# Value weighing in runs of two pairs with the maxima behind them, and key parts made by GpSimd in the second cross attention

**Profile.** One profiled execution on the slowest core, in us unless ns is written; L12 is line 12 of the kernel. 1 busy time (PEld: TensorE's weight loads), 2 busy tenths in 40 slices (PEclk: granted clock), 3 DMA queues, 4 the chain that ended last, 5 costly groups with the idle time before them and its releaser, 6 DMA issues. The chain is left out here.

```text
span 2295.1 us, 76576 instructions
## 1 busy us (share of the span) xinstructions
PE 2113.2 (92%) x30372; PEld 1499.5 (65%) x30374; DVE 1566.4 (68%) x4611; ACT 1335.3 (58%) x2314; POOL 827.4 (36%) x697
## 2 busy tenths in 40 slices
PE   4999999999999999979977779999999999999699
PEld 2577767777777777659864347666667767666455
DVE  3777777777777766647744557777777777777567
ACT  2566666666666666632222247767777777777454
POOL 4555555555555555205520222222223223222100
PEclk7999999999999999989977879999999999999889
DMA  5755555555555555310000155445544554554100
GB/s 149 169 146 143 143 141 143 144 145 144 143 143 140 144 138 140 72 34 1 0 18 0 53 137 146 114 109 123 142 115 109 142 130 109 124 140 104 76 8 11
DMA packets 88404, 248.77 MB, mean 108 GB/s; under 512 B 17680, under 2 KB 20152, under 8 KB 87888
## 3 DMA queue, kind: packets, MB, share of 16 engines
q1 hardware_dynamic: 79504, 198.66, 36.0%
q10 hardware_dynamic: 8640, 46.08, 7.0%
HBM read 90.48 MB, written 0.92 MB: 40 GB/s over the span
## 5 line engine op out<-in xcount | busy, mean ns | idle before, releaser
L843 DVE CUSTOM_DVE_ANT_0 p_scratch<-p_row_ps,p_maskb 128x500 f32<-128x500 f32 x768 | 503.2, 674 | 244.4 <-issue 235.0
L845 DVE TENSOR_REDUCE p_mxp<-p_row_ps 128x1 f32<-128x500 f32 x768 | 496.4, 674 | 186.3 <-PE p_row_ps L565 184.3
L588 PEld LDWEIGHTS p_sT_ps<-p_qpack,p_kpack 128*128 128x128 bf16 (+1 forms) x6144 | 440.5, 100 | 223.8 <-issue 57.6
L565 PE MATMUL p_row_ps<-p_kpack,p_qpack 128*128 128x500 bf16 x1536 | 547.9, 381 | 34.6 <-DVE p_mxp L845 14.4
L588 PE MATMUL p_sT_ps<-p_qpack,p_kpack 128*128 128x112 bf16 (+1 forms) x6144 | 548.0, 213 | 14.5 <-ACT p_qpack L761 10.8
L729 ACT ACTIVATE p_pT<-p_sT_ps 128x896 f32<-128x896 f32 x512 | 468.9, 916 | 65.9 <-PE p_sT_ps L588 58.0
L471 POOL TENSOR_TENSOR p_kpart<-p_krest,p_zero 128x500 bf16<-128x500 f32 x192 | 197.0, 1026 | 643.0 <-DVE p_krest L868 642.8
L604 PE MATMUL p_pv_ps<-p_pT,p_vx 128*32 128x112 f32 (+1 forms) x12288 | 405.9, 263 | 8.4 <-issue 7.4
L604 PEld LDWEIGHTS p_pv_ps<-p_pT,p_vx 128*32 128x32 f32 (+1 forms) x12288 | 285.8, 109 | 50.7 <-issue 8.9
L584 PE MATMUL p_sT_ps<-p_pen,identb 128*128 128x448 bf16 (+2 forms) x1024 | 284.3, 306 | 13.2 <-ACT p_qpack L761 10.6
L731 ACT ACTIVATE p_pT<-p_sT_ps 128x448 f32<-128x448 f32 x512 | 278.1, 543 | 0.0
(11 more groups left out here) (239 smaller groups left out, 2327.6 us busy)
## 6 DMA issues: line engine op xcount, KB each, us to landing
p_kpack<-p_kpart SPq DMA_DIRECT2D x768, 187.5 KB, 6.3
x_ctxT<-in_ctxT ACTq DMA_DIRECT2D x60, 750.0 KB, 7.4
p_maskb<-in_mask SPq DMA_DIRECT2D x64, 328.1 KB
p_maskT<-in_maskT SPq DMA_DIRECT2D x32, 336.0 KB, 7.0
e_w<-in_w SPq DMA_DIRECT2D x2, 2048.0 KB
x_ctxT<-in_ctxT SPq DMA_DIRECT2D x2, 1500.0 KB
p_kpack<-p_ones SPq DMA_DIRECT2D x8, 375.0 KB
p_qstack<-p_kpack SPq DMA_DIRECT2D x24, 112.0 KB, 2.3
```

The lines of the kernel that those rows point to most:

```text
L565: pe.matmul(row_ps[:, (SB * t + k) % 2, 0:SW], qpack[:, s, t, :, :].rearrange("x h q -> x (h q)"), kpack[:, s, t, k * SW:(k + 1) * SW], st ...
L588: mm = pe.matmul(sT_ps[0:m, k, c:c + ROWS].rearrange("x (h q) -> x h q", q=T), kpack[:, s, t, j * KC:j * KC + m], qpack[:, s, t, :, 0:T], ...
L843: dve.tensor_tensor_reduce(scratch[:, turn, :], bank, maskb[:, s, k * SW:(k + 1) * SW].bitcast(F32), 1.0, -3.0e38, ALU.add, ALU.max, mxp[: ...
L845: dve.tensor_reduce(mxp[:, t, k:k + 1], bank, AX.X, ALU.max).then_inc(s_taken, 1)
```

**Timings so far.**

| | before |
|---|---|
| median of 3 runs | 2297.7 us (2290.66 to 2303.75) |
| profiled execution, its own time / span | 2297.11 us / 2295.1 us |
| TensorE matmul busy | 2113.2 us, 92% |
| TensorE weight load busy | 1499.5 us, 65% |
| VectorE busy | 1566.4 us, 68% |
| ScalarE busy | 1335.3 us, 58% |
| GpSimd busy | 827.4 us, 36% |
| mean granted clock | 0.958 of full |

**Task.**

```python
q, k, v = x @ Wq.T + bq, ctx @ Wk.T + bk, ctx @ Wv.T + bv    # 16 heads of 8
scores = einsum('bhqd,bhkd->bhqk', q * 8 ** -0.5, k)
scores = where(mask == 0, -1e9, scores)                      # first layer only
probs = softmax(scores, axis=-1)
out = einsum('bhqk,bhkd->bhqd', probs, v)                    # heads joined
return out @ Wo.T + bo
```

**Patch.** The weighing now does two pairs in a row, in the even steps, with the maxima behind it in steps 0 and 4; four probability buffers replace two (the two new ones lie in `HN` and `XN`). The gather sorts both heads of a pair at once, in matmuls half as wide, so that `normalise` works on 56 columns and writes the projection's input itself; the value bias goes through Wo once, at the start. The gather moves to step 7, the projection to step 0 of the batch after. In the unmasked attention ScalarE copies the keys out in f32, and GpSimd makes all three parts from the copy.

```diff
 def split_keys(b, s, packed):
     for u in range(SB):
+        if not masked:
+            pool.wait_ge(k0_ready, SB * b + u + 1)
...
+            pool.tensor_tensor(kpart[:, s, 0, cols], krest[:, u, :], zero[:, 0:1].to_broadcast([C, SW]), ALU.add).then_inc(kcast_ready, 1)
+            pool.wait_ge(kcast_ready, SB * b + u + 1)
+            pool.tensor_tensor(krest[:, u, :], krest[:, u, :], kpart[:, s, 0, cols], ALU.subtract).then_inc(krest_ready, 1)
         pool.wait_ge(krest_ready, SB * b + u + 1)
...
 def select(b):
     pe.wait_ge(pv_taken, 2 * b + 2)
     for what in range(2):
-        for t in range(PAIRS):
-            g = t // 2
-            mm = pe.matmul(m1_ps[32 * g:32 * g + 32, what * C:what * C + ROWS], res["gather"][:, what, t % 2, :], pv_sb[:, t // HALF, (t % HALF) * ROWS:(t % HALF + 1) * ROWS],
-                           start=(t % 2 == 0), stop=(t % 2 == 1))
+        for parity in range(2):
+            for h in range(2):
+                for g in range(HALF):
+                    t = 2 * g + parity
+                    c = t % HALF * ROWS + h * T
+                    mm = pe.matmul(m1_ps[32 * g:32 * g + 32, what * T:(what + 1) * T], res["gather"][:, what, parity, h, :], pv_sb[:, t // HALF, c:c + T],
+                                   start=(parity + h == 0), stop=(parity + h == 2))
...
 # TensorE, batch(i, s, first, last), step t
-        pe.wait_ge(krest_ready, SB * (b + 1) + 1)
+        pe.wait_ge(keys_taken, SB * (b + 1) + 1)
         keys(1 - s, 1)
...
+    if t == 7 and not first:
+        pe.wait_ge(v_ready, SB * b + 3)
+        select(b - 1)
     row_scores(i, s, t, 1, first)
...
-    if t >= 6:
-        weigh(b, s, t - 6, first)
-    elif not first:
-        weigh(b - 1, 1 - s, t + PAIRS - 6, False)
-    row_scores(i, s, t, 2, first)
+    if t % 2 == 0 and not first:
+        weigh(b - 1, 1 - s, t, b == 1)
+        weigh(b - 1, 1 - s, t + 1, b == 1)
     if t == 0 and not first:
...
         turn_maxima(b - 1, 1)
+    if t == 0 and b > 1:
...
+        project(b - 2)
     if t == 4:
...
         turn_maxima(b, 0)
+    row_scores(i, s, t, 2, first)
...
 # ScalarE: take_keys without a mask
+        act.activation(krest[:, u, :], m0_ps[:, 0:SW], ACT.Identity, bias=bias[:, 1:2]).then_inc(k0_ready, 1)
...
 # VectorE: normalise
-    dve.reciprocal(rrec[:, :], m1_ps[:, C:C + ROWS]).then_inc(recip_ready, 1)
+    dve.reciprocal(rrec[:, :], m1_ps[:, T:2 * T]).then_inc(recip_ready, 1)
     dve.wait_ge(recip_ready, b + 1)
-    dve.tensor_tensor(o_nrm[:, :], m1_ps[:, 0:ROWS], rrec[:, :], ALU.mult).then_inc(onrm_ready, 1)
+    dve.tensor_tensor(oT[:, :], m1_ps[:, 0:T], rrec[:, :], ALU.mult).then_inc(oT_ready, 1)
```

More of the change, by code:

```diff
@@ L223, in load_phase @@
         todo = [(res["XT"], ins["xT"]), (res["gates"], ins["gates"]), (res["ident"], ins["ident"]),
-                (res["headsel"], ins["headsel"]), (res["rmsw"], ins["rmsw"])]
+                (res["rmsw"], ins["rmsw"])]
         @block.sync
@@ L230, in _ @@
             sp.dma_start(qsel32[:, :, :], ins["qsel"]).then_inc(loaded, 16)
-            sp.dma_start(res["gather"][:, :, :, :], ins["gather"]).then_inc(loaded, 16)
+            sp.dma_start(res["gather"][:, :, :, :, :], ins["gather"]).then_inc(loaded, 16)
             sp.wait_ge(loaded, 16 * (len(todo) + 2))
@@ L253, in xattn_phase @@
 def xattn_phase(nc, res, w, now, mask, ph):
-    XN, UPD, B = res["XN"], res["UPD"], res["B"]
+    XN, HN, UPD, B = res["XN"], res["HN"], res["UPD"], res["B"]
     tokens = res["tokens"]
@@ L268, in xattn_phase @@
     THIRDS = PAIRS * SB
+    OUT = HALF * ROWS
     with ExitStack() as ctx:
@@ L287, in xattn_phase @@
         mpart = sb("mpart", [C, PAIRS, 2], BF16)
-        pT = sb("pT", [C, 2, KCH * ROWS])
+        pT2 = sb("pT", [C, 2, KCH * ROWS])
+        pT = [pT2[:, 0, :], pT2[:, 1, :], HN[:, 0:KCH * ROWS], XN[:, 0:KCH * ROWS]]
         pv_sb = sb("pv_sb", [C, 2, HALF * ROWS])
-        rrec = sb("rrec", [C, ROWS])
-        o_nrm = sb("o_nrm", [C, ROWS])
-        oTa = sb("oTa", [C, T])
+        rrec = sb("rrec", [C, T])
+        obias = sb("obias", [C, 1])
         oT = sb("oT", [C, T])
@@ L324, in xattn_phase @@
         k0_ready = sem("k0_ready")
+        kcast_ready = sem("kcast_ready")
         krest_ready = sem("krest_ready")
@@ L345, in xattn_phase @@
         recip_ready = sem("recip_ready")
-        onrm_ready = sem("onrm_ready")
-        oTa_ready = sem("oTa_ready")
+        bias_done = sem("bias_done")
+        obias_ready = sem("obias_ready")
         oT_ready = sem("oT_ready")
@@ L362, in xattn_phase @@
         SETUPS = 5 + masked
+        keys_taken = krest_ready if masked else k0_ready
         def query_bank(n):
@@ L464, in _, with split_keys @@
             pool.wait_ge(set_up, SETUPS)
-            def split_keys(b, s):
+            def split_keys(b, s, packed):
                 for u in range(SB):
                     cols = slice(u * SW, (u + 1) * SW)
+                    if not masked:
+                        pool.wait_ge(k0_ready, SB * b + u + 1)
+                        if u == 0 and packed is not None:
+                            for half in range(2):
+                                pool.wait_ge(kpack_dma[s][half], packed)
+                        pool.tensor_tensor(kpart[:, s, 0, cols], krest[:, u, :], zero[:, 0:1].to_broadcast([C, SW]), ALU.add).then_inc(kcast_ready, 1)
+                        pool.wait_ge(kcast_ready, SB * b + u + 1)
+                        pool.tensor_tensor(krest[:, u, :], krest[:, u, :], kpart[:, s, 0, cols], ALU.subtract).then_inc(krest_ready, 1)
                     pool.wait_ge(krest_ready, SB * b + u + 1)
@@ L497, in batch @@
                 if not last:
-                    split_keys(b + 1, 1 - s)
+                    split_keys(b + 1, 1 - s, None if first else 16 * SLOTS * (i + s))
                     if masked:
@@ L507, in _ @@
                 make_pen0(0)
-            split_keys(0, 0)
+            split_keys(0, 0, None)
             if masked:
@@ L541, in place_queries @@
                     x = qlive[:, p // 2, :] if masked else qstack[:, p // 2, b * T:(b + 1) * T]
-                    mm = pe.matmul(m1_ps[:, p * T:(p + 1) * T], res["qsel"][:, p % 2, :], x, start=True, stop=True)
+                    mm = pe.matmul(m0_ps[:, p * T:(p + 1) * T], res["qsel"][:, p % 2, :], x, start=True, stop=True)
                 mm.then_inc(qpack_done, 1)
@@ L603, in weigh @@
                     m = keys_of(j)
-                    mm = pe.matmul(pv_ps[32 * g:32 * g + 32, (t % HALF) * ROWS:(t % HALF + 1) * ROWS], vx[0:m, s, j, t, :], pT[0:m, t % 2, j * ROWS:(j + 1) * ROWS], start=(j < 4), stop=(j >= KCH - 4))
+                    mm = pe.matmul(pv_ps[32 * g:32 * g + 32, (t % HALF) * ROWS:(t % HALF + 1) * ROWS], vx[0:m, s, j, t, :], pT[t % 4][0:m, j * ROWS:(j + 1) * ROWS], start=(j < 4), stop=(j >= KCH - 4))
                 mm.then_inc(pv_done, 1)
@@ L618, in project @@
                 pe.wait_ge(oT_ready, b + 1)
-                pe.matmul(m1_ps[:, 0:T], wo[:, :], oT[:, :], start=True, stop=True).then_inc(out_done, 1)
+                pe.matmul(pv_ps[:, OUT:OUT + T], wo[:, :], oT[:, :], start=True, stop=True).then_inc(out_done, 1)
             def batch(i, s, first, last):
@@ L628, in batch @@
                             pe.wait_ge(ctx_dma[1 - s], 16 * (i + s))
-                        if b:
-                            pe.wait_ge(mT_ready, 4 * b - 2)
                         keys(1 - s, 0)
                     if t == 1 and not last:
-                        pe.wait_ge(krest_ready, SB * (b + 1) + 1)
+                        pe.wait_ge(keys_taken, SB * (b + 1) + 1)
                         keys(1 - s, 1)
                     if t == 2 and not last:
-                        pe.wait_ge(krest_ready, SB * (b + 1) + 2)
+                        pe.wait_ge(keys_taken, SB * (b + 1) + 2)
                         keys(1 - s, 2)
[L638 to L641, removed]
+                    if t == 5:
                         pe.wait_ge(v_ready, SB * b + 2)
                         values(s, 2)
-                    if t == 5 and not last:
-                        pe.wait_ge(v_ready, SB * b + 3)
-                        place_queries(b + 1)
                     if t >= 5:
@@ L655, in batch @@
                         key_scores(b - 1, 1 - s, t + PAIRS - 5, (2,), False)
[L657 to L662, removed]
-                    if t >= 6:
-                        weigh(b, s, t - 6, first)
-                    elif not first:
-                        weigh(b - 1, 1 - s, t + PAIRS - 6, False)
-                    row_scores(i, s, t, 2, first)
+                    if t % 2 == 0 and not first:
+                        weigh(b - 1, 1 - s, t, b == 1)
+                        weigh(b - 1, 1 - s, t + 1, b == 1)
                     if t == 0 and not first:
                         if b > 1:
-                            pe.wait_ge(out_taken, b - 1)
+                            pe.wait_ge(oT_ready, b - 1)
                         turn_maxima(b - 1, 1)
```

(118 more changed lines are left out.)

**After the run.** The edit cost 3.1% of the run time.

| | before | after |
|---|---|---|
| median | 2294.18 us (2289.69 to 2303.75, 4 runs) | 2367.38 us (2361.87 to 2378.32, 4 runs) |
| span of the profiled execution | 2295.1 us | 2359.9 us |
| first attention, first to last row score | 919.8 us | 911.4 us |
| second attention, first to last row score | 804.5 us | 878.8 us |

The ratio is 1.0314, with a 95% interval of 1.0286 to 1.0342: 73 us slower. By the two profiled executions the first attention gained 8 us and the second lost 74.

The account below looks back on a forecast made before the run. TensorE's stream was taken to bound both attentions. Savings of 0.56 us a batch in the first and 0.76 in the second, times 32 each, took 42 us off 2297.7: about 2256 us, range 2220 to 2294.

Parts of the forecast that it names:

- the sum for TensorE: Both attentions, TensorE's stream: 0.68 + 0.3 + 0.4 - 0.62 - 0.2 = 0.56 us saved per batch in the first, 0.76 in the second.
- 13 us a batch against 25, hidden if the packing still lands in time: Second attention, GpSimd: four passes per third instead of two, near 1.0 us each, claimed to cost no time.
- The slower case that was named: Second attention: late packed keys, 2 us wait per batch at first row score, gather fully doubled; about 2320 us; slower 0.11.
- its full double: Gather's loads in the slower case: 64 loads costing twice the 0.77 us that 32 took.
- The runs of two weighings: Exits from 32-column tiles to row scores: pairing leaves four of eight a batch, saving 4 x 0.17 = 0.68 us.
- 18 were forecast: First attention: the gain in us from 0.56 us saved per batch, times 32.
- The maxima: Maxima placed behind a weighing instead of a row score: two pauses, counted 0.15 us each, 0.3 us saved.
- The second attention's own share: Second attention: 0.76 us saved per batch, times 32, including perhaps 0.2 us from VectorE's three lost passes.
- priced at 0.45 us more: Gather's loads: 64 instead of 32, columns halved, estimated 0.45 us more; its own exit costs another 0.17 us.
- the 0.4 us for the shorter normalising: Row scores waiting behind normalising: half its width and the joining of heads go, gaining about 0.4 us.
- the 0.2 us taken back for VectorE's banks: Odd steps: no weighing between row scores, so VectorE's two banks run short, losing 0.2 us.
- the 0.2 us for the wait behind VectorE's passes: Second attention: VectorE loses three passes and TensorE a wait behind them, gaining perhaps 0.2 us.

**Why the prediction was wrong.**

The kernel was forecast at 2256 us, 42 below the kernel before, and took 2367.38, 73 above it. The main cause is a loop of the second attention that the sum for TensorE doesn't contain: a batch's first row score, the next batch's key projection, GpSimd's passes, the packing by DMA, the next first row score. Its legs sum to 27.8 us in the changed kernel, where a batch of the kernel before took 25.4. Two parts of the change lengthen it, GpSimd's longer passes and a context load that starts later, and the later load does most of it. With the key parts made by GpSimd as the only change the kernel took 2318.62 us, 24 more than the 2295.1 before it. With the context load moved from step 4 to step 5 on top of that, it took 2361.15. With the whole change but no context loads in the second attention it took 2247.01, 47 below the kernel before.

- **GpSimd's passes.** "13 us a batch against 25, hidden if the packing still lands in time" is the step that failed. The passes took 13.6 to 13.8 us, a little over what was said; but the load of an engine was set against the length of a batch, and not the loop. Its other legs, 2.2 to 3.3 us ahead and 10 us or more of packing behind, bring it to 25.9 us and more, where a batch in the new order, with the key parts as before and no context loads, took 24.1.
- **The context load.** No term stood for it. The third part of the values went from step 4 to step 5 (the diff above doesn't show it), and the load waits for those matmuls. With GpSimd's longer passes an unmoved load is issued 0.65 us before they end and leaves early; moved, it is issued 1 to 2 us after they end, inside the packing, whose last leg then is 11.3 to 11.5 us instead of 10.1. With the key parts as before, the same move makes the key projection wait for the context (1.56 us in the batch read), and the kernel took 2306.02 us. The load is on ScalarE's queue and the packing on SyncE's, yet the load slows the packing: without loads the last leg is 8.31 us. The Trainium skill, "DMA: Bandwidth & Descriptors", section "Queues, rings and completion order", says that these two queues are rings on the same 16 engines, which serve them in turn. The traces agree with the sharing, by the 8.31 us; the turns themselves no run here shows.
- **TensorE's clock.** No term stood for it either. Behind the waits the granted clock fell to 0.50 near the start of most batches read; the mean of 1500 to 1850 us is 0.95, and 1.00 without context loads. There the first leg was 2.23 and GpSimd's 13.58 us, against 2.72 and 13.81 in the changed kernel. By these rows the lower clock costs an estimated 0.7 us a batch. With the key parts alone and the context late the mean is 0.99 and the time 2361.15 us, so the clock isn't the main cause.
- **The slower case that was named**, late packed keys, is the one that came, but not with its figures. It had a wait of 2 us and the gather at its full double. With 2 us times 32, and the gather's 0.77 - 0.45 = 0.32 us times 64, on top of 2256, that adds up to 2340 us, not the 2320 that stood there. The wait was 2.9 us at the row score, the gather was no part of it, and the time was 2367.
- **The runs of two weighings.** Two share one pause of 0.17 us, as forecast. The Trainium skill, "TensorEngine Tiling (Array Packing)", section "Key Properties", says that a change of tiling mode drains TensorE; the traces agree, with 0.17 us between the weighings read and the row score behind them. In the first attention, where the key parts stayed as they were and the rest of the new order came with the runs, five kernels took 8 to 22 us less than the 919.8 before; 18 were forecast.
- **The maxima** were to save 0.3 us a batch. Ahead of their loads the list of waits of before has 51 pauses and 11.3 us in all, from 1450 to 2100 us, and that of the changed kernel 12 and 3.4 us: about 0.3 us a batch less, as forecast.
- **The second attention's own share** was put at 24 us. With key parts as before and no context loads it took 767.5 us, 37 less than before. How much of this the missing loads give wasn't separated; the list of waits of before has none for the context. So that 2247.01 us lies near the forecast doesn't bear the sum out.
- **The gather** was priced at 0.45 us more; its loads took 0.88 against 0.77 us, 0.11 more. The pause of 0.25 us now stands ahead of them; 0.17 behind them was forecast.
- **Not measured apart:** the 0.4 us for the shorter normalising (its reciprocal went from 858 to 498 ns), the 0.2 us taken back for VectorE's banks, and the 0.2 us for the wait behind VectorE's passes.

Not tried: the whole change with the context loaded earlier, and the kernel before without context loads.

**What to carry to other kernels.**

When work moves to an idle engine, add up the loop that it lies in, from the instruction that starts it to the one that waits for its result a batch later, transfers included; the engine's busy share says nothing of that. When a matmul moves, look for the DMA that waits for it: the load moves too, and may fall among transfers that are on the path. The key parts alone cost 24 us, the rest of the change 11, and both together 73, so test the parts of a change both apart and with each other's side effects.

**What the runs showed of the hardware.**

- 64 loads of 32 columns for f32 matmuls of 56 columns took 0.88 us, 32 for 112 columns 0.77 us: half the width for little more in all.
- A DMA of 750 KB lengthened the packing's last leg by 3 us (8.31 against 11.29 us) in the whole change, though it moves a third of what the packing moves (twelve transfers of 187.5 KB).
- VectorE's cast of 128x4 took 432 ns in the changed kernel's second attention, 173 before, and 192 with the key parts alone. In the changed kernel's trace, 1450 to 2050 us, the 21 casts that overlap a GpSimd pass took 672 ns in the mean, and the 22 others 171 to 174. With the key parts put back no cast there overlaps a pass, and all took about 173.
- Behind waits of 2.3 to 4.3 us of TensorE's weight load the granted clock fell to 0.50 in nine of twelve batches of the changed kernel, and the leg from the first row score to GpSimd's first pass went from 2.18 to as much as 3.30 us.
